# Attention block with feed-forward on one Trainium2 chip: norm row spread by a product, first loads on two queues, opening stage in another order

### What is the reference?

```python
x = x + conv(_ln_c(x))            # _ln_c: norm over the 384 channels
t = tokens(x)
t = t + ffn(_ln_t(t))             # _ln_t: norm over the channels of a token

def conv(x):                      # DIM 384, PD 96, QK 16
    x_attn, x_skip = x[:, :96], x[:, 96:]
    xn = norm(x_attn) * ln_w + ln_b
    qkv = bn1(w_qkv @ xn)         # 128 rows: q 16, k 16, v 96
    attn = softmax(q.T @ k * scale)
    out = v @ attn.T
    return bn2(w_proj @ relu(concat([out, x_skip])))

def ffn(x):                       # 384 -> 1536 -> 384
    return gelu(x @ kron(c_fc_1, c_fc_2).T) @ kron(c_proj_1, c_proj_2).T
```

### What was edited?

The norm row is loaded once, as one partition of 192 numbers, on ScalarE's queue, and a product with a column of ones spreads it into a PSUM bank, from which VectorE reads it. The channel loads of chunks 0 and 1 go to ScalarE's queue too; the other loads stay on SyncE's. VectorE takes the statistics of chunk 3 ahead of the maxima of chunk 0 (those of chunk 4 stand ahead of the maxima of chunk 2, as before). On GpSimd, ScalarE and TensorE the roots, scalings and qkv products of a chunk stand earlier in the order; the half-precision copy of the values is a call of its own (`high_v`) and stands later. The stack copies signal keys and queries on two semaphores. Left out of the diff: the declarations of tensors and semaphores (`ln_row` is 1 x 192, `LN_AT` is column 256 of bank 7), and unchanged lines.

```diff
@@ -91,7 +91,8 @@
 SHIFT_RESIDUAL_AT = {(1, 5): 0, (2, 5): 1, (3, 5): 2}
-N_QKV_LOADS, N_SCALE_LOADS, N_LOADS = 4, 2, 12
+N_QKV_LOADS, N_SCALE_LOADS, N_LOADS = 3, 2, 12
+EARLY_CHANNELS = 2
 TOPS_ROW_AT, BOUNDS_AT = (0, 14), (0, 15)
@@ -446,11 +451,11 @@
             sp.dma_start(raw_qkv[:, :], A["w_qkv"]).then_inc(qkv_loaded, 16)
-            sp.dma_start(ln[:, :], A["ln"].partition_broadcast(P)).then_inc(qkv_loaded, 16)
             for t in range(TPC):
...
             for j in range(NCH):
-                sp.dma_start(xch[:, ds(j * CH, CH)], A["x"][:, ds(j * CH, CH)]).then_inc(x_arrived[j], 16)
+                if j >= EARLY_CHANNELS:
+                    sp.dma_start(xch[:, ds(j * CH, CH)], A["x"][:, ds(j * CH, CH)]).then_inc(x_arrived[j], 16)
                 if j >= 1:
@@ -501,6 +506,13 @@
+            def spread_ln():
+
+                pe.wait_ge(ones_ready, 1)
+                pe.wait_ge(ln_loaded, 16)
+                mm(ps[:, SET_UP_BANK, LN_AT:LN_AT + 2 * PD], ones[0:1, :], ln_row[:, :], start=True, stop=True
+                   ).then_inc(ln_spread, 1)
+
             def set_up_qkv():
@@ -538,7 +550,8 @@
                 if j >= 1:
-                    pe.wait_ge(stk_copied, j)
+                    pe.wait_ge(ks_copied, j)
+                    pe.wait_ge(stk_copied, min(j, NG))
                 bk = bank16(2, BF16)
@@ -559,7 +572,9 @@
                 n = c * TPC + t
-                pe.wait_ge(stk_copied, c + 1)
+                if c == 0:
+                    pe.wait_ge(stk_copied, 1)
+                pe.wait_ge(ks_copied, c + 1)
                 if n >= 2:
@@ -804,55 +819,57 @@
                     first_max_tile(c, t)
             def phase_a():
+                spread_ln()
                 set_up_qkv()
                 pe.wait_ge(w_qkv_ready, 1)
                 qkv_products(0)
                 qkv_products(1)
                 turn_stacks(0)
                 qkv_products(2)
+                qkv_products(3)
                 first_maxima(0, 0, 2)
                 turn_stacks(1)
                 first_maxima(0, 2, 2)
-                qkv_products(3)
                 first_maxima(1, 0, 2)
-                turn_stacks(2)
                 first_maxima(1, 2, 2)
                 qkv_products(4)
+                turn_stacks(2)
                 first_maxima(2, 0, 2)
                 turn_stacks(3)
                 first_maxima(2, 2, 2)
-                first_maxima(3, 0, TPC)
+                first_maxima(3, 0, 2)
                 qkv_products(5)
-
+                first_maxima(3, 2, 2)
+                qkv_products(6)
+
+                max_rows(0)
                 turn_stacks(4)
-                qkv_products(6)
-                max_rows(0)
                 early_scores(0)
                 early_scores(1)
                 early_values(0)
                 early_values(1)
-                first_maxima(4, 0, 2)
                 early_values(2)
                 early_values(3)
+                first_maxima(4, 0, 2)
+                early_values(4)
+                qkv_products(7)
+                early_values(5)
                 turn_stacks(5)
-                qkv_products(7)
-                early_values(4)
+                early_values(6)
                 first_maxima(4, 2, 2)
-                early_values(5)
+                early_values(7)
                 first_maxima(5, 0, 2)
-                early_values(6)
+                early_values(8)
+                turn_stacks(6)
                 first_maxima(5, 2, 2)
-                early_values(7)
-                turn_stacks(6)
-                early_values(8)
+                early_values(9)
                 first_maxima(6, 0, 2)
-                early_values(9)
+                early_values(10)
                 turn_stacks(7)
                 set_up_scales()
                 first_maxima(6, 2, 2)
-                early_values(10)
+                early_values(11)
                 first_maxima(7, 0, 2)
-                early_values(11)
                 early_values(12)
                 first_maxima(7, 2, 2)
                 pe.wait_ge(v_lo, NCH)
@@ -881,10 +898,13 @@
             qkv_loads = [(bn1[:, :], A["bn1"]), (ident[:, :], A["ident"])]
-            assert len(qkv_loads) + 2 == N_QKV_LOADS
+            assert len(qkv_loads) + 1 == N_QKV_LOADS
+            act.dma_start(ln_row[:, :], A["ln"].rearrange("(o n) -> o n", o=1)).then_inc(ln_loaded, 16)
             with nc.allow_non_contiguous_dma(reason="small vectors, once"):
...
                     act.dma_start(dst, src).then_inc(qkv_loaded, 16)
+            for j in range(EARLY_CHANNELS):
+                act.dma_start(xch[:, ds(j * CH, CH)], A["x"][:, ds(j * CH, CH)]).then_inc(x_arrived[j], 16)
             act.sem_inc(g_ready, len(UP_BANKS))
@@ -907,6 +927,10 @@
                 last.then_inc(qkv_scaled, 1)
+
+            def high_v(j):
+
+                s = value_slot(j)
                 act.wait_ge(qkv_scaled, j + 1)
@@ -958,10 +982,9 @@
                 src = bank16(2, BF16)
-                last = act.activation(ks[0:NROW, ds(j * CH, CH)], src[0:NROW, 0:CH], ACT.Copy)
+                act.activation(ks[0:NROW, ds(j * CH, CH)], src[0:NROW, 0:CH], ACT.Copy).then_inc(ks_copied, 1)
                 if j < NG:
-                    last = act.activation(qs[0:NSTK, ds(j * CH, CH)], src[0:NSTK, CH:2 * CH], ACT.Copy)
-                last.then_inc(stk_copied, 1)
+                    act.activation(qs[0:NSTK, ds(j * CH, CH)], src[0:NSTK, CH:2 * CH], ACT.Copy).then_inc(stk_copied, 1)
                 if j == 0:
@@ -1049,45 +1072,61 @@
             act.activation(table[:, :], ones[:, 0:1], ACT.Exp)
             copy_weights()
             scale_qkv(0)
-            for j in range(EARLY_CHUNKS):
-                stack_k(j)
-                stack_q(j)
-                if j + 1 == EARLY_CHUNKS:
-                    copy_stacks(j)
-                scale_qkv(j + 1)
-                if j + 1 < EARLY_CHUNKS:
-                    copy_stacks(j)
+            high_v(0)
+            stack_k(0)
+            stack_q(0)
+            scale_qkv(1)
+            high_v(1)
+            copy_stacks(0)
+            stack_k(1)
+            stack_q(1)
+            scale_qkv(2)
+            copy_stacks(1)
+            scale_qkv(3)
+            high_v(2)
+            stack_k(2)
+            stack_q(2)
+            copy_stacks(2)
+            stack_k(3)
+            stack_q(3)
+            high_v(3)
+            copy_stacks(3)
+            scale_qkv(4)
+            high_v(4)
             stack_k(4)
             copy_stacks(4)
             early_exponentials(0)
             early_exponentials(1)
             early_exponentials(2)
+            early_exponentials(3)
+            early_exponentials(4)
             scale_qkv(5)
-            early_exponentials(3)
+            high_v(5)
+            early_exponentials(5)
+            early_exponentials(6)
             stack_k(5)
-            early_exponentials(4)
+            early_exponentials(7)
             copy_stacks(5)
-            early_exponentials(5)
             scale_qkv(6)
-            early_exponentials(6)
+            early_exponentials(8)
             scale_qkv(7)
-            early_exponentials(7)
+            early_exponentials(9)
             stack_k(6)
-            early_exponentials(8)
             copy_stacks(6)
+            early_exponentials(10)
+            high_v(6)
             stack_k(7)
-            early_exponentials(9)
+            early_exponentials(11)
             copy_stacks(7)
-            early_exponentials(10)
+            high_v(7)
+            early_exponentials(12)
             skip_tile(0, 0)
-            early_exponentials(11)
+            early_exponentials(13)
             skip_tile(0, 1)
-            early_exponentials(12)
+            early_exponentials(14)
             skip_tile(0, 2)
-            early_exponentials(13)
+            early_exponentials(15)
             skip_tile(0, 3)
-            early_exponentials(14)
-            early_exponentials(15)
             skip_high(0)
             for n in range(UNITS):
                 unit(n)
@@ -1109,6 +1148,7 @@
             link(v.memset(ones[:, :], 1.0))
+            v.sem_inc(ones_ready, 1)
             link(v.memset(col_scale[:, :], 1.0 / SKIP_SCALE))
@@ -1120,8 +1160,9 @@
                 v.sem_inc(bn_var_ready, 1)
-                v.tensor_tensor(w1, raw_qkv[:, :], ln[:, 0:PD], ALU.mult)
-                link(v.tensor_tensor(junk, raw_qkv[:, :], ln[:, PD:], ALU.mult))
+                v.wait_ge(ln_spread, 1)
+                v.tensor_tensor(w1, raw_qkv[:, :], ps[:, SET_UP_BANK, LN_AT:LN_AT + PD], ALU.mult)
+                link(v.tensor_tensor(junk, raw_qkv[:, :], ps[:, SET_UP_BANK, LN_AT + PD:LN_AT + 2 * PD], ALU.mult))
                 v.tensor_reduce(sc[:, 1:2], w1, AX.X, ALU.add)
@@ -1487,8 +1528,8 @@
             stats(2)
+            stats(3)
             maxima(0)
-            stats(3)
             maxima(1)
@@ -1613,24 +1654,35 @@
             g.wait_ge(bn_var_ready, 1)
```

(38 more changed lines are left out.)

### What did one profiled run look like?

The page is one execution under the profiler, slowest core; times in us unless marked ns, Lnnn a source line. Parts: engine busy times, 40 slices in busy tenths (PEclk is TensorE's granted clock), DMA queues, the critical chain, the costliest instruction groups (busy, mean ns, idle before and its releaser), DMA issues.

```text
span 269.2 us, 5927 instructions; the slowest of 8 cores (264.0 to 269.2 us)
## 1 busy us (share of the span) xinstructions
PE 233.8 (87%) x2238; PEld 162.4 (60%) x2238; DVE 199.3 (74%) x543; ACT 189.8 (71%) x298; POOL 167.0 (62%) x140
## 2 busy tenths in 40 slices
PE   0256878899989999999999999997999999999891
PEld 0244645687855777677777777776789655443230
DVE  0858798868889978888888888776258898979141
ACT  2046555548759778989999898995955676667940
POOL 0047467658039878997989879896976001102990
PEclk9999999999999999999999999999999999999999
DMA  6999989500000000060000700007002500000057
GB/s 113 186 277 282 279 214 105 106 0 2 0 0 2 2 0 5 17 102 2 2 0 2 119 0 2 2 4 118 2 2 36 81 2 0 2 1 1 2 194 273
DMA packets 13852, 17.13 MB, mean 64 GB/s; under 512 B 3488, under 2 KB 12960, under 8 KB 13824
## 3 DMA queue, kind: packets, MB, share of 16 engines
q1 hardware_dynamic: 11424, 13.54, 21.0%
q0 software_dynamic: 2112, 3.15, 7.2%
q10 hardware_dynamic: 288, 0.07, 0.1%
HBM read 10.46 MB, written 3.15 MB: 51 GB/s over the span
## 4 chain that ended last, share of the span: by engine, by line
PE 71%; DVE 7%; ACT 6%; DMA 5%; issue 5%; POOL 3%; SPq 1%; ACTq 0%; POOLq 0%; DVEq 0%
PE ps L609 9%; PE ps L716 9%; PE ps L556 7%; PE ps L642 6%; PE ps L644 6%; PE ps L646 5%; PE ps L639 5%; DMA xtok<-in_xtok 5%; PE ps L593 5%; PE ps L750 4%; PE ps L741 4%; PE ps L565 2%; PE ps L774 2%; PE ps L530 2%; PE ps L584 2%
## 5 line engine op out<-in xcount | busy, mean ns | idle before, releaser
L1610 POOL TENSOR_TENSOR pool<-pool 128x1024 f16<-128x1024 f32 x46 | 99.7, 2192 | 17.5 <-ACT pool L982 17.2
L1269 DVE TENSOR_REDUCE mxp<-ps 128x1 f32<-128x512 f32 x96 | 64.4, 689 | 11.6 <-PE ps L556 10.0
L982 ACT ACTIVATE pool<-ps 128x1024 f32<-128x1024 f32 x56 | 56.8, 1032 | 1.3 <-PE ps L609 1.3
L978 ACT ACTIVATE pool<-ps 128x1024 f16<-128x1024 f32 x46 | 47.4, 1030 | 13.0 <-PE ps L609 12.9
L642 PE MATMUL ps<-vs,pool 128*128 128x97 f16 x368 | 52.8, 206 | 0.4 <-DVEq L1198 0.4
L644 PE MATMUL ps<-vs,pool 128*128 128x96 f16 x368 | 52.7, 207 | 0.0
L646 PE MATMUL ps<-vs,pool 128*128 128x97 f16 x368 | 52.6, 205 | 0.0
L1020 ACT ACTIVATE pool<-ps,gelu_scale 128x512 f32<-128x512 f32 x48 | 31.1, 690 | 13.1 <-PE ps L741 12.9
L644 PEld LDWEIGHTS ps<-vs,pool 128*128 128x128 f16 x368 | 35.8, 97 | 6.8
L642 PEld LDWEIGHTS ps<-vs,pool 128*128 128x128 f16 x368 | 35.5, 97 | 5.8 <-issue 0.9
L556 PE MATMUL ps<-ks,qs 96*128 96x512 bf16 x96 | 36.5, 382 | 0.5 <-DVE mxp L1269 0.4
(11 more groups left out here) (179 smaller groups left out, 455.7 us busy)
## 6 DMA issues: line engine op xcount, KB each, us to landing
xtok<-in_xtok SPq DMA_DIRECT2D x7, 768.0 KB, 14.3
xtok<-shift_row POOLq DMA_DIRECT2D x4, 768.0 KB, 6.7
wide<-in_x SPq DMA_DIRECT2D x8, 192.0 KB, 12.7
out<-xtok SPq DMA_DIRECT2D x4, 384.0 KB, 2.9
xtok<-in_xtok SPq DMA_DIRECT2D x4, 192.0 KB, 7.9
out<-xtok SPq DMA_DIRECT2D x1, 768.0 KB, 3.6
out<-xtok SPq DMA_DIRECT2D x4, 192.0 KB, 2.9
wp_raw<-in_w_proj_t SPq DMA_DIRECT2D x1, 576.0 KB, 7.6
```

The costliest lines, as they stand in the source:

```text
L978: act.activation(p_hi[:, i % RING, :].rearrange("p (h n) -> p h n", h=KPU), scores, ACT.Exp, scale=SCALE).then_inc(high_act, 1)
L982: act.activation(p32[:, i % RING, :].rearrange("p (h n) -> p h n", h=KPU), scores, ACT.Exp, scale=SCALE).then_inc(exp_done, 1)
L1269: v.tensor_reduce(mxp[:, t, c:c + 1], ps[:, MAX_BANKS[n % 2], :], AX.X, ALU.max).then_inc(mx_free, 1)
L1610: g.tensor_tensor(p_lo[:, i % RING, :], p32[:, i % RING, :], p_hi[:, i % RING, :], ALU.subtract).then_inc(low_pool, 1)
```

### How long did it take before?

| | |
|---|---|
| time, median of 3 | 270.28 us (270.12 to 270.64) |
| profiled execution, own time | 270.97 us |
| span of its slowest core (core 2) | 269.2 us |
| spans of the 8 cores | 264.0 to 269.2 us |
| TensorE busy | 233.8 us (87%) |
| VectorE busy | 199.3 us (74%) |
| ScalarE busy | 189.8 us (71%) |
| GpSimd busy | 167.0 us (62%) |

### What did the forecast say?

It took a ring of VectorE, GpSimd, ScalarE and TensorE in fixed order to bound the first 50 us, TensorE being busy behind it. About 3.5 us gained, less 0.6 us, gave 270.3 - 2.9 = 267.4 us, range 265.2 to 269.6.

### Did it help?

The edit cost 0.68% of the run time.

The changed kernel took 271.96 us (median of 5 executions) where the kernel before took 270.17 us in as many: 0.7% slower, ratio 1.0068 with a 95% interval of 1.0048 to 1.0087. One of the five executions of the changed kernel was a slow one, 284.92 us with two cores of one die at a lower granted clock (0.88 and 0.92); it counts in the median and not in the ratio. The profiled execution took 272.07 us; its slowest core is core 0, with a span of 270.3 us.

A forecast was written before the change was run, and what follows sets the result against it.

The forecast's parts named there:

- The statistics of chunk 3 can follow those of chunk 2 at once: VectorE, opening: moved up from 29.92 us, they run once their tokens have landed, estimated at about 25 us.
- the waits for score tiles: VectorE between maxima in the opening: these waits go, 1.7 us for the one shown and about 1 us for smaller ones.
- the front: Norm row and loads: chunk 0 gains perhaps 1.5 us; fewer small packets ahead of chunk 1's tokens give about 0.5 us.
- About 3.5 us at the first exponential: End of the opening: the summed gain at the first exponential, which stood at 49.93 us before.
- Moving stack 4 behind the transposes of the row maxima: TensorE, opening: takes about half a microsecond out of the way to the first exponential.
- Behind it TensorE is busy 9.66 of 10 us, with unchanged work, so an earlier start is kept, less 0.6 us: After the first exponential: the earlier start is kept, less 0.6 us for reordered value products and exponentials; net 2.9 us.
- The way to the other side: Later maxima of chunks 0 and 1 and deferred value copies stall TensorE; first exponential stays at 50 us; 271.3 us; slower 0.07.

### Why was the prediction wrong?

The prediction was 267.4 us, faster with a chance of 0.86. The kernel went from 270.17 to 271.96 us. The main cause is the order in which the change puts the work from the first value products on (the second half of the opening stage), which hands VectorE its score tiles later and makes TensorE wait for VectorE ahead of the main loop: 2.32 us on every core, where it had waited 1.12 us. With TensorE's and ScalarE's order of that half alone put back, the changed kernel took 268.5 us against 270.6 us of the kernel before on the same chip (ratio 0.994); with that half alone put into the kernel before, it took 273.9 us (ratio 1.013). A value tile below is one tile's value product on TensorE, and the stretch is the time from the first exponential to that of the main loop.

- **"The statistics of chunk 3 can follow those of chunk 2 at once": right in direction, its effect too large.** They began at 22.3 us instead of 28.6 us in the mean of the cores. But the waits for score tiles, which the prediction had as gone (2.7 us), mostly came back elsewhere: those over 0.2 us on core 4 were 1.7, 1.5 and 0.4 us before the change and 0.4, 1.3 and 1.4 us after it. The maxima of the first four chunks were complete only 1.75 us sooner, what the front gave included (42.0 instead of 43.8 us).
- **"About 3.5 us at the first exponential": it gained 2.2 us** (46.25 instead of 48.49 us, mean of the cores). The front gave less than assumed: VectorE waited for the identity's load in place of the norm row's and started at 7.1 instead of 7.3 us, where I had 1.5 us. The tokens of chunk 1 were taken up at 15.3 instead of 16.0 us, near the 0.5 us that I had. Moving stack 4 behind the transposes of the row maxima did let these go sooner, but VectorE's copy of the row stands behind its statistics of chunk 5: TensorE waited 1.36 us for it where it had waited 0.51 us. Which share of the 2.2 us is the front's and which that of the new order was not separated.
- **"Behind it TensorE is busy 9.66 of 10 us, with unchanged work, so an earlier start is kept, less 0.6 us": this is the step that failed.** The busy share spoke for TensorE as the bound only under the old order, and only for the window that was read, 60 to 70 us; at 75 us, outside it, TensorE already waited 1.12 us for VectorE. VectorE's last maxima and the preparation of scales between them form a run of about 11 us at the end of the stretch, and TensorE waits for it before the main loop. The change puts the score tiles of chunks 4 and 5 behind more value products: the pair that ends chunk 5 follows value tile 8 and the transposes of stack 6, where it had followed value tile 6. On core 4 VectorE waited 3.54 us for one pair where it had waited 2.43 us, and 1.22 us for another where it had waited 0.35 us; TensorE's waits up to the main loop, for all engines, then came to 2.8 us, from 1.5 us. The stretch grew from 28.9 to 31.3 us in the mean and fell to 28.8 us with the order put back. About 0.6 us of the 2.4 us are not the order's: two cores before ran all their value tiles at full rate and none after. Between cores of the same rate the order cost 1.6 to 1.9 us where the prediction took off 0.6 us. Six of these score tiles alone, moved ahead by one or two value tiles, gave back 1.3 to 1.6 us, so their place is the main part. What makes the other 0.4 to 0.6 us (ScalarE's scaling of chunk 5, which stands behind exponential 4 and for which GpSimd waited 4.76 us instead of 0.73 us, is a candidate) was not separated.
- **The main loop, which the prediction took as unchanged, lost 1.5 us.** 0.5 us of it, in every core, goes back to one VectorE product (the mean row times the scales) that took 2.73 instead of 1.69 us: on every core it ended 0.41 to 0.42 us behind a GpSimd subtraction, which ScalarE's skip tiles, put later by the change, had delayed. With the skip tiles alone put back it took 2.06 us, the main loop without a fall of the clock 122.6 instead of 123.1 us, and the kernel 271.5 us (ratio 1.003). The other 1.0 us, in the mean, are falls of TensorE's granted clock to the lower of its two levels (1.2 instead of 2.4 GHz): five of the eight cores had one in the main loop, which cost each about 1.6 us (124.7 against 123.1 us); before none had. Two of the five came at 80 us, right behind a wait of TensorE for VectorE's maxima that had grown from 0.2 to 1.2 us with that product; the cause of the other three stays open.
- **The way to the other side that the prediction named** had the first exponential staying at 50 us. It did not stay; the gain was made, and was given back behind it. Its 1 us for the new order was too little: with that half alone the kernel was 3.3 us slower.

Sum, means of the cores: -2.2 + 2.4 + 1.5 = +1.6 us with rounding, beside the +1.8 us of the measured time. Against the forecast of -2.9 us, 1.3 us are missing at the first exponential, 1.8 us in the stretch and 1.5 us in the main loop.

### What carries over to other kernels?

- A high busy share of one engine shows what bounds a stretch under the present order only. Before an earlier start is counted as kept, look at which engine has the last unbroken run of work in the stretch, and whether the change hands that engine its input later in relation to the start.
- In a kernel where each engine has a fixed order, the tiles that feed the engine which finishes last go first, ahead of work that only keeps the busiest engine busy. Six score tiles moved ahead shortened the stretch here by 1.3 to 1.6 us on cores of the same rate, but the time fell only together with the skip tiles put back (ratio 1.000; 1.006 with the score tiles alone). The first half of the change was worth about 2 us alone, and the second half cost more than that.
- Moving small work of a third engine (the skip tiles) can lengthen an instruction of another: compare the duration of every instruction before and after, not only the waits. Here one VectorE product grew by 1.0 us and the main loop by 0.5 us.

### What did the runs show of the hardware that was not expected?

**Waits of 1.2 us and the granted clock.** TensorE's wait for the maxima behind VectorE's long product (mean row times scales) was the same in all cores of a kernel. Falls of the granted clock in the slices at 75 or 80 us went with it:

| TensorE's wait | kernels | cores with a fall at 75 to 85 us |
|---|---|---|
| 1.23 us | changed; second half alone in the kernel before; six score tiles ahead | 14 of 24 |
| 0.57 to 0.85 us | skip tiles back; second half put back but the skip tiles left late; six score tiles ahead and skip tiles back | 0 of 24 |
| 0.2 us | before; second half put back | 0 of 16 |

The Trainium skill, TensorE: Matmul & The Clock Gate, section "HAM oscillation — how this bites in real kernels", tells of a kernel in which waits for a DMA between groups of products put the engine back to the lower clock, each time anew. Here the falls went with a wait for another engine, of 1.23 us. Moving the skip tiles alone took the wait and the falls away together (from 7 of 8 cores to none with the six tiles ahead, from 2 of 8 to none without); what in the wait brings the fall is not shown. Falls at 180 to 190 us do not follow it: they came on 0 cores before, 3 after, and 2 to 5 in each experiment, and cost about 1.6 us each too. Of the other executions only each core's mean granted clock is on record. It was 0.955 or lower on 6 of 280 cores of the kernel before (35 executions), on 9 of 32 of the changed kernel (4 executions) and on 14 of 32 with the second half put back (4 executions). That points to the change, and not to its second half alone; the cause stays open.

**The granted clock is not the rate of the products.** Nearly all cores ran the first two or three value tiles at half rate, whatever the column said: all eight in six of the kernels, six before the change, and three with the second half alone. Before the change, core 4 (granted clock 1.00 all through) and core 1 (0.50 until 45 us), from TensorE's timeline:

```profile
49.55 1.86 PE L593 MATMUL ps<-vq,pool 128*128 128x97 f32 x8
...
51.63 1.86 PE L593 MATMUL ps<-vq,pool 128*128 128x97 f32 x8
...
54.56 1.07 PE L593 MATMUL ps<-vq,pool 128*128 128x97 f32 x8
```

```profile
48.58 1.03 PE L593 MATMUL ps<-vq,pool 128*128 128x97 f32 x8
...
49.66 1.03 PE L593 MATMUL ps<-vq,pool 128*128 128x97 f32 x8
```

Core 1 came through the stretch in 27.5 us, core 4 in 29.4 us. The same program thus differs by 2 us between cores, as much as the change itself brought or cost, and a comparison of stretches has to set cores of the same rate beside each other.
